# Causal mask moved from TensorE products to a GpSimd select in a 32-head attention layer

## The edit

The mask product into `st_pair` goes, and the transposed scores of a head are made by two products of 256 and 128 columns, where there were four. The query and key tiles have one row more, 20 in the one and 1 in the other, so the negated input of the activation is shifted by 20, and Sigmoid stands where Exp stood. The entries above the diagonal are set to zero in `PTS` by a GpSimd `affine_select`, one for each pair of heads, over four blocks of 128 columns; `pv` waits for it. A slot of `PTS` has 512 columns in place of 384 and the ring has 8 slots in place of 10.

```diff
-LAG_ST, LAG_PV, LAG_M = 7, 10, 5
+LAG_ST, LAG_CUT, LAG_PV, LAG_M = 7, 8, 10, 5
-R_PTS = 10
+R_PTS = 8
-        PTS = sb("PTS", [P, R_PTS, SW], F32, ph1)
+        PTS = sb("PTS", [P, R_PTS, 2 * T], F32, ph1)
...
+            def cut(p):
+                pool.wait_ge(S["pr"], 2 * p + 2)
+                r = 2 * p % R_PTS
+                own = PTS[:, r:r + 2, :].rearrange("p h (k q) -> p (h k) q", q=T)[:, :, 0:P]
+                nc.gpsimd.affine_select(own, own, [[0, 4], [1, P]], ALU.is_ge, zero, base=0, channel_multiplier=-1).then_inc(S["cut"], 1)
...
             for g in range(STEPS):
                 b, s = divmod(g, PAIRS)
+                if LAG_CUT <= g < NP + LAG_CUT:
+                    cut(g - LAG_CUT)
...
-                nc.scalar.activation(PTS[:, (2 * p + half) % R_PTS, :], st_pair[:, half, 0:SW], ACT.Exp, scale=-1.0).then_inc(S["pr"], 1)
+                nc.scalar.activation(PTS[:, (2 * p + half) % R_PTS, 0:SW], st_pair[:, half, 0:SW], ACT.Sigmoid, scale=-1.0).then_inc(S["pr"], 1)
...
-            for name, dst, at in (("ident", identb, K_ID), ("mask", maskb, K_MASK + P)):
-                twice = K[:, at:at + P].rearrange("p (o k) -> p o k", o=1).broadcast_to((P, NT, P))
-                nc.scalar.activation(dst[:, :, :], twice, ACT.Copy).then_inc(S[name], 1)
+            nc.scalar.activation(identb[:, :], ident, ACT.Copy).then_inc(S["ident"], 1)
...
+            nc.vector.memset(strips[:, 0:NT, :, MROWS:MROWS + 1], DEEP)
+            nc.vector.memset(strips[:, NT:2 * NT, :, MROWS:MROWS + 1], 1.0).then_inc(S["pads"], 1)
...
-                    q = QT[g % OCTS][0:MROWS, 0, (2 * j + half) % OCT, :]
-                    k = QT[g % OCTS][0:MROWS, 1, (2 * j + half) % OCT, :]
+                    q = QT[g % OCTS][0:MROWS + 1, 0, (2 * j + half) % OCT, :]
+                    k = QT[g % OCTS][0:MROWS + 1, 1, (2 * j + half) % OCT, :]
                     to = st_pair[:, half, :]
-                    nc.tensor.matmul(to[:, 0:T], maskb[:, 0, :], identb[:, :, :], start=True, stop=False)
-                    nc.tensor.matmul(to[:, P:T], k[:, P:T], q[:, P:T], start=False, stop=False)
-                    nc.tensor.matmul(to[:, 0:P], k[:, 0:P], q[:, 0:P], start=False, stop=True)
-                    nc.tensor.matmul(to[:, T:SW], k[:, 0:P], q[:, P:T], start=True, stop=True).then_inc(S["stt"], 1)
+                    nc.tensor.matmul(to[:, 0:T], k[:, 0:P], q[:, 0:T], start=True, stop=True)
+                    nc.tensor.matmul(to[:, T:SW], k[:, P:T], q[:, P:T], start=True, stop=True).then_inc(S["stt"], 1)
...
-                pe.wait_ge(S["pr"], 4 * q + 4)
+                pe.wait_ge(S["cut"], 2 * q + 2)
...
-                for key, to, blocks in ((0, slice(0, T), slice(0, 3, 2)), (1, slice(P, T), slice(1, 2))):
+                for key, to, at in ((0, slice(0, T), slice(0, T)), (1, slice(P, T), slice(T, SW))):
                     for r in range(4):
-                        probs = PTS[:, (4 * q + r) % R_PTS, :].rearrange("p (k q) -> p k q", q=P)[:, blocks, :]
+                        probs = PTS[:, (4 * q + r) % R_PTS, at]
```

More of the change, by code:

```diff
@@ L26 @@
 HUGE = 3.0e38
+DEEP = 20.0
 SLOT = 8 * D
@@ L169, in layer @@
         nb = sb("nb", [P, 2, NT, OCT], F32, ph1)
-        identb = sb("identb", [P, NT, P], BF16, ph1)
-        maskb = sb("maskb", [P, NT, P], BF16, ph1)
+        identb = sb("identb", [P, P], BF16, ph1)
         rden = sb("rden", [P, 2, T // 32], F32, ph1)
@@ L215, in layer @@
         names = """w_in0 w_in1 w_in2 w_in3 w_in4 w_in5 w_in6 w_in7 w_in8 w_in9 k_in x_in0 x_in1 x_in2 x_in3 xh0 xl0 xl1 xt_in0 xt_in1 xn_in gu_in0 gu_in1 wd_in0 wd_in1
-                   ident mask pads v_init w_hi w_lo xh xl
-                   proj vals t1 rope hi rest mid lo v_sb stk00 stk01 stk02 stk03 stk10 stk11 stk12 stk13 stk20 stk21 stk22 stk23 stk30 stk31 stk32 stk33 sc mx mp0 mp mt_t mt_c mq0 mq1 stt pr pv tt rd pk on oh ol yp
+                   ident pads v_init w_hi w_lo xh xl
+                   proj vals t1 rope hi rest mid lo v_sb stk00 stk01 stk02 stk03 stk10 stk11 stk12 stk13 stk20 stk21 stk22 stk23 stk30 stk31 stk32 stk33 sc mx mp0 mp mt_t mt_c mq0 mq1 stt pr cut pv tt rd pk on oh ol yp
                    res ln_dve ln_var ln_rstd y_out yt yh yl
@@ L373, in chan_lo @@
                 nc.gpsimd.tensor_tensor(OL[:, c, :], ON[:, c, :], OH[:, c, :].bitcast(F32), ALU.subtract).then_inc(S["ol"], 1)
+            zero = nc.gpsimd.to_reg(0.0)
             rest(0, 0, 0)
@@ L775, in _ @@
             for h in range(OCT):
-                last = nc.vector.memset(own[:, :, :, h, SROWS + h:SROWS + h + OCT + 1:OCT], 1.0)
-            last.then_inc(S["pads"], 1)
+                nc.vector.memset(own[:, :, :, h, SROWS + h:SROWS + h + OCT + 1:OCT], 1.0)
+            nc.vector.memset(strips[:, 0:NT, :, MROWS:MROWS + 1], DEEP)
+            nc.vector.memset(strips[:, NT:2 * NT, :, MROWS:MROWS + 1], 1.0).then_inc(S["pads"], 1)
             nc.vector.memset(MP[:, :, :, :], 0.0).then_inc(S["pads"], 1)
@@ L982, in maxima @@
                 for t in range(NT):
-                    last = nc.tensor.matmul(bAV[0:MCOLS, T + t * P:T + (t + 1) * P], MP[:, g % 2, t, :], identb[:, 0, :], start=True, stop=True)
+                    last = nc.tensor.matmul(bAV[0:MCOLS, T + t * P:T + (t + 1) * P], MP[:, g % 2, t, :], identb[:, :], start=True, stop=True)
                 last.then_inc(S["mt_t"], 1)
@@ L1060, in _ @@
             pe.wait_ge(S["ident"], 1)
-            pe.wait_ge(S["mask"], 1)
             for at in (2, 3):
```

## What the kernel has to compute

```python
scores = jnp.einsum('bqhd,bkhd->bhqk', xq, xk) * scale
causal = jnp.tril(jnp.ones((T, T), dtype=bool))
scores = jnp.where(causal[None, None], scores, NEG_INF)
probs = jax.nn.softmax(scores.astype(jnp.float32), axis=-1).astype(xq.dtype)
out = jnp.einsum('bhqk,bkhd->bqhd', probs, xv).reshape(B, T, C)
```

## The kernel as it stood

| | |
|---|---|
| median of 3 runs | 383.49 us (382.21 to 383.57) |
| span of the profiled execution | 380.6 us |
| PE busy | 358.7 us (94%), 2474 products |
| DVE busy | 251.5 us (66%) |
| ACT busy | 205.4 us (54%) |
| POOL busy | 124.6 us (33%) |
| share of the chain that ended last | PE 72%, ACT 8%, DMA 7%, POOL 4%, DVE 3% |

### Profiler output for the unedited kernel

The page is one execution under the profiler, slowest core; times in us unless marked ns, Lnnn a source line. Parts: engine busy times, 40 slices in busy tenths (PEclk is TensorE's granted clock), DMA queues, the critical chain, the costliest instruction groups (busy, mean ns, idle before and its releaser), DMA issues.

```text
span 380.6 us, 7299 instructions
## 1 busy us (share of the span) xinstructions
PE 358.7 (94%) x2474; PEld 276.6 (73%) x2474; DVE 251.5 (66%) x895; ACT 205.4 (54%) x387; POOL 124.6 (33%) x143
## 2 busy tenths in 40 slices
PE   7998698899999999997999999999999999999992
PEld 5785375677777666775777778888888888878882
DVE  5828677577668867779437458777555655467776
ACT  5975377684856767497543562464434433322221
POOL 4153126260544525383331201344332223111111
PEclk9998799999999999999999999999999999999997
DMA  7959927659291876939900400114112211001111
GB/s 261 364 92 212 171 42 106 130 93 193 53 166 32 129 159 106 197 75 184 231 26 0 146 29 0 28 52 143 43 40 83 83 28 29 0 0 57 56 55 55
DMA packets 79985, 37.59 MB, mean 99 GB/s; under 512 B 68688, under 2 KB 73168, under 8 KB 79952
## 3 DMA queue, kind: packets, MB, share of 16 engines
q1 hardware_dynamic: 77072, 35.08, 41.0%
q10 hardware_dynamic: 2880, 2.10, 2.8%
HBM read 17.24 MB, written 2.10 MB: 51 GB/s over the span
## 4 chain that ended last, share of the span: by engine, by line
PE 72%; ACT 8%; DMA 7%; POOL 4%; issue 3%; DVE 3%; SPq 2%; ACTq 0%; POOLq 0%; DVEq 0%
PE bank L906 7%; PE bank L908 6%; PE bank L907 6%; PE bank L1030 5%; PE st_pair L906 5%; PE st_pair L908 5%; PE st_pair L907 5%; DMA QT<-QS 5%; PE s_pair L906 5%; PE s_pair L908 5%; PE s_pair L907 5%; PE st_pair L1013 3%; PE bank L1135 3%; PE bank L1136 3%; DMA w_raw<-wqkvo 2%
## 5 line engine op out<-in xcount | busy, mean ns | idle before, releaser
L491 ACT ACTIVATE PTS<-st_pair 128x384 f32<-128x384 f32 x128 | 57.5, 490 | 34.0 <-PE st_pair L1016 29.0
L699 DVE CUSTOM_DVE_ANT_0 SM<-s_pair,K 128x128 bf16<-128x128 f32 (+1 forms) x172 | 52.5, 352 | 22.4 <-PE s_pair L998 22.1
L352 POOL TENSOR_TENSOR RQ<-RQ,QS 128x256 f32<-128x256 f32 x32 | 23.0, 718 | 78.0 <-ACT QS L468 77.8
L337 POOL TENSOR_TENSOR GL<-gu_raw,GH 128x1024 fp32r<-128x1024 f32 x11 | 27.0, 2452 | 65.1 <-ACT GH L531 65.1
L621 ACT ACTIVATE f_a<-f_c 128x512 f32<-128x512 f32 x22 | 13.9, 632 | 55.8 <-DVE f_c L831 55.8
L699 DVE CUSTOM_DVE_ANT_0 SM<-bank,K 128x128 bf16<-128x128 f32 x84 | 26.6, 354 | 19.1 <-PE bank L998 19.1
L1013 PE MATMUL st_pair<-identb,maskb 128*128 128x256 bf16 x128 | 35.5, 277 | 3.5 <-DMA QT<-MT 1.8
L906 PE MATMUL st_pair<-YH,GH 128*128 128x512 f32 x80 | 31.2, 390 | 0.0
L907 PE MATMUL st_pair<-YL,GH 128*128 128x512 f32 x80 | 31.1, 389 | 0.0
L908 PE MATMUL st_pair<-YH,GL 128*128 128x512 f32 x80 | 31.1, 389 | 0.0
L906 PE MATMUL s_pair<-YH,GH 128*128 128x512 f32 x76 | 29.9, 393 | 0.0
(11 more groups left out here) (150 smaller groups left out, 973.4 us busy)
## 6 DMA issues: line engine op xcount, KB each, us to landing
gu_raw<-wgu SPq DMA_DIRECT2D x11, 512.0 KB, 4.2
w_raw<-wqkvo SPq DMA_DIRECT2D x6, 512.0 KB, 9.5
wd_raw<-wd SPq DMA_DIRECT2D x11, 256.0 KB, 2.9
RES<-x SPq DMA_DIRECT2D x4, 512.0 KB, 4.0
out<-o SPq DMA_DIRECT2D x7, 256.0 KB, 2.0
XR<-xT SPq DMA_DIRECT2D x3, 512.0 KB, 5.2
w_raw<-wqkvo ACTq DMA_DIRECT2D x4, 256.0 KB, 4.7
QT<-QS SPq DMA_TRANSPOSE x64, 3.4
```

What stands on the lines that cost most here:

```text
L491: nc.scalar.activation(PTS[:, (2 * p + half) % R_PTS, :], st_pair[:, half, 0:SW], ACT.Exp, scale=-1.0).then_inc(S["pr"], 1)
L699: last = nc.vector.tensor_tensor_reduce(out=SM[:, (2 * p + half) % 3, cols], in0=bS[(2 * p + half) % 3][:, cols], in1=above, scale=1.0, sc ...
```

## Expected

The prediction took TensorE to set the attention loop's pace, except from 160 to 180 us. It summed 383.5 - 12.9 (products out) + 3 (given back) = 373.6 us, with a range of 368.5 to 381.

## On the chip

Faster: a run takes 1.3% less time than it did.

The changed kernel took 378.52 us (median of 4 runs, 376.54 to 379.06), the kernel before 383.40 us (382.21 to 383.57). The ratio is 0.9873, with a 95% interval of 0.9843 to 0.9903: 4.9 us faster, half of what was forecast. The profiled execution took 378.68 us and has a span of 377.0 us; its mean granted clock is 0.979, against 0.981 before.

A forecast was written before the change was run, and what follows sets the result against it.

The forecast's parts named there:

- what a head saves: TensorE, attention loop: mask product and one of three score products out, 0.28 us a head to about 0.165, saving 0.115.
- the activation and the ring: Sigmoid on the same 384 columns takes the same time as Exp; the ring of eight is freed one step early.
- I leave out the 16 heads of the stretch that other engines fill: 112 heads give 12.9 us: Of 14.7 us for 128 heads on TensorE, 12.9 counted; left out: 160 to 180 us, with VectorE and ScalarE about as full.
- I give 3 us back: Attention loop: 3 us returned because the shorter step lets VectorE, the transposes and GpSimd end last more often.
- the forecast's bounds: One 128x512 select per pair on GpSimd, 64 in all: 0.5 to 1.4 us each, leaving GpSimd under full load.

## Looking back

### Why the forecast of 373.6 us was wrong

The kernel took 378.52 us. The direction was right, but the measured gain of 4.9 us is half of the 9.9 forecast.

**The main cause.** The forecast took 12.9 us for the products out of TensorE and gave 3 us back for everything else; the runs gave 8.0 us back. In the steps that carry the rotary pieces (the bf16 parts into which rotated queries and keys are split, by ScalarE and GpSimd) TensorE no longer sets the pace once its products are gone: it waits, and its clock falls. So the products taken out were worth 6.7 us with nothing added (376.67 us, with no selects at all), not 12.9; of the missing 6.2 us 3.2 to 3.9 are waiting and 2.3 to 3.0 the clock, which the forecast put at nothing. The selects cost another 2.4 us, measured on top of the kernel before (385.74 against 383.35 us), or 2.7 us at full clock (below).

**Right: what a head saves.** The forecast took 0.28 us a head down to 0.165. The trace has 0.17. From the 18th to the 38th of the loop's 73 steps, 17 of 20 became some 0.23 us shorter.

**Right: the activation and the ring.** Sigmoid took 489 ns where Exp took 490. ScalarE shows no wait for the value products to free a slot of the ring of eight.

**Wrong: "I leave out the 16 heads of the stretch that other engines fill: 112 heads give 12.9 us".** The stretch was chosen by busy time, which is a mean over 20 us. The one that it left out, from 160 to 180 us, does lose (2.7 us from step 52 to 57), but so do two that it counted in full: steps 14 to 18 (from 61 us on) lost 0.9 us against the kernel before and steps 38 to 46 (129 to 148 us) 1.45. The steps that count are those in which the pieces go through ScalarE and GpSimd and then by transposes to the next heads. Before the change such a chain already ended just in time: a transpose of 5.36 us stood in the chain that ended last, at 129 us, where TensorE was 97% busy (38.79 us of 40 between 120 and 160 us). A shorter TensorE step does not shorten that chain (8.0 us from GpSimd's first operation to the landing before, 8.1 with the products out), so around it the saving turns into waits. With neither selects nor a fallen clock, steps 38 to 46 gave -0.2 us in place of 1.8; not all of this was traced to single waits. Busy for 97% meant that TensorE filled the steps, not that it set each of them.

**Missed: the clock.** In the profiled execution after the change TensorE's granted clock is 1.2 GHz from 67.7 to 71.1 and from 173.5 to 176.9 us, behind waits of 0.5 to 2.0 us; before the change it was 2.4 GHz in both stretches. Two extra products of 128 columns per head in 17 of the 64 pairs, with no use but to keep TensorE going there, kept the clock full and made the kernel without selects 2.3 us faster (376.67 to 374.33 us), and the changed kernel 1.5 us (378.52 to 377.03 us; here one unfilled run lies among the filled ones, so this size is less sure). The time came back where the clock had been low: 0.95 us from step 14 to 18 and 1.5 us from step 52 to 57 of the changed kernel. The Trainium skill, page "TensorE: Matmul & The Clock Gate", section "HAM oscillation — how this bites in real kernels", says that a TensorE that waits for data between bursts can drop to half rate and pay for it after each wait. The traces agree that the clock can fall where TensorE waits, and that this has a price: 1.00 in the filled stretches and 0.57 in the same windows without filling. They do not show waits alone deciding it. The waits here are shorter than those of that section's kernel. With selects of 8 columns the waits near the first stretch were 0.90, 0.51 and 1.57 us and the clock stayed full; with no selects it fell after 0.89 and 0.51. In the kernel before with the selects added, which keeps its mask products, it fell as well, in the second of two waits (1.36 and 1.31 us). So what sets off the fall stays open; that it costs time is what the filling shows.

**Mis-sized: "I give 3 us back".** This one term was to hold the select's load, the shorter step's waits and the transposes. Together with the fallen clock, for which the forecast had no term, they took 8.0 us (12.9 - 4.9). The select alone is 2.4 us, or 2.7 at full clock: with the filling in both, the changed kernel took 377.03 us and the one without selects 374.33. Its duration was within the forecast's bounds (0.64 us, with 0.5 to 1.4 forecast). It costs by filling GpSimd: cut to 8 of 128 columns a block, with the same order and waits, the kernel took 375.60 us, no more than without a select (376.67 us, at a somewhat lower clock). Moving three weight splits (GpSimd operations of 2.4 us) to later steps brought nothing (379.92 us): the step that the split had delayed fell from 4.11 to 2.04 us, but a moved split delayed a later select, and the half-clock stretch doubled.

The terms as measured: without selects and with a full clock the kernel gained 9.7 us on the kernel before beside it (383.99 to 374.33 us), so the steps that TensorE did not set cost 3.2 us of the 12.9. The fallen clock took the gain without selects from 9.7 to 6.7 us, and the selects cost 2.4. That gives 383.4 - 12.9 + 3.2 + 3.0 + 2.4 = 379.1, against 378.5 measured. By the times in place of the gains the clock's share is 2.3 us (376.67 - 374.33) and the waiting's 3.9; either figure for the waiting includes what the extra products cost. The changed kernel itself, filled, gained 7.0 us (383.99 to 377.03 us), which is 12.9 less 3.2 for waiting and 2.7 for the selects; without the filling it gained 4.9. The shares are differences of medians with ranges of 1 to 5 us, so each is good to about a microsecond at best.

### What to carry to other kernels

Before multiplying a saving by all steps of a pipelined loop, follow the chain of waits through one whole period. A chain of other engines and transposes that ends just in time in some steps keeps its length, and an engine that is 97% busy can still not be what sets those steps. Taking work from TensorE, or adding waits to it, can also take its clock: look at the granted clock of the stretches where it idles most, and remember that a busy window at half clock looks fuller than it is. An engine that is busy for 33% of the span (GpSimd before the change) can be full where its work comes in bursts, and there a short new operation in its queue delays everything behind it: 64 selects of 0.64 us cost 2.4 to 2.7 us.

### What the runs showed of the hardware

Extra TensorE work made a kernel faster: 376.67 to 374.33 us with 68 unneeded products. In the seven runs of the kernel before beside the filled kernels the fastest had the highest mean granted clock (380.59 us at 0.991) and the slowest the lowest (385.91 us at 0.977), with the other five at 382.89 to 384.91 us and 0.979 to 0.982. The changed kernel does not follow this: its fastest run, 376.54 us, had 0.975, and one of 378.68 us had 0.979.

A select of 512 f32 columns took 0.64 us on GpSimd and one of 32 columns 0.23 us, some 0.85 ns a column over a fixed part of about 0.2 us.

Beside the selects a small VectorE operation takes longer. This is the second operation on the maxima, which has both inputs in SBUF, in the changed kernel between 60 and 220 us (busy us, mean ns, then idle us before it):

```profile
L722 DVE SCALAR_TENSOR_TENSOR MP<-nb,MP 128x16 bf16<-128x16 f32 x13 | 5.3, 409 | 0.4
```

and in the kernel without selects:

```profile
L720 DVE SCALAR_TENSOR_TENSOR MP<-nb,MP 128x16 bf16<-128x16 f32 x13 | 2.7, 207 | 0.4
```

It takes 409 ns with selects and 207 without. The Trainium skill, page "SBUF — State Buffer", section "Who interferes with whom", says that a VectorE instruction with two inputs in SBUF contends with a GpSimd instruction that reads SBUF. The two means agree with that. They mix two cases: in the changed kernel 8 of the 16 operations took 0.49 to 0.55 us, each with a select that had begun 0.11 to 0.17 us earlier, and ended within 0.03 us of it; in the kernel before with selects added, where in seven cases the select began in the 0.02 us after the operation's start, it took 0.175 us. What of this reaches the end was not tested.
